# Moving table loads, takes and one transpose in the order of ScalarE and TensorE

### What is the reference?

```python
# block 0: attention, 16 heads of 16
xn = layer_norm(x, norm_w, norm_b)
att = softmax(einsum('bnhl,bmhl->bnmh', q, k) + mask, axis=2)
y = einsum('bnmh,bmhl->bnhl', att, v)
h = layer_norm(y, sb_norm_w, sb_norm_b) * (1 + scale) + shift
x = x + silu(h) @ out_w + out_b
# block 1: selective state space, 512 channels, 16 states
xn = layernorm(x) * (1 + scale) + shift
x_in, z = split(xn @ in_proj_w.T)
u = silu(causal_conv(x_in, taps=4) + conv_b)
dt_r, B, C = split(u @ x_proj_w.T, [64, 80])
dt = softplus(dt_r @ dt_proj_w.T + dt_proj_b)
# for each token t:
h = h * exp(dt_t * A) + (dt_t * u_t) * B_t
y_t = (h * C_t).sum(states)
y = (y + u * D_param) * silu(z)
x = x + gate * (y @ out_proj_w.T)
```

### What was edited?

Some entries of the tables of places are changed. The loads of the table with Tanh (`exp_and_others`) are placed by hand: behind the first inverse deviation of the middle stage, ahead of the wait of the first tanh of u, and ahead of the wait of the first tanh of z. The load for the softplus stands at k = 35 in place of 39, and x_dbl is taken at k = 36 in place of 38. All four normalisations of y stand at k = 3, the modulation at k = 6 to 8, and the takes of C2 and B2 at k = 3, that of C3 at 11. T4, the transpose of the probabilities of the fifth pair, is turned ahead of DT0 on TensorE and taken at k = 37 in place of 38.

```diff
-TURNED_AT = (9, 21, 24, 28, 38, 42, 48, 52)
-YR_AT, YZ_AT = 2, (3, 3, 4, 4)
-H_AT, TH_AT = (7, 7, 8, 8), (9, 10)
+TURNED_AT = (10, 21, 24, 28, 37, 42, 48, 52)
+YR_AT, YZ_AT = 2, (3, 3, 3, 3)
+H_AT, TH_AT = (6, 7, 7, 8), (9, 10)
...
-Q_AT, K_AT, C_AT = (58, 59), (61, 61), (1, 1, 5, 9)
+Q_AT, K_AT, C_AT = (58, 59), (61, 61), (1, 1, 3, 11)
...
-KEEP_AT = (53, 54)
+KEEP_AT, LOG_AT = (53, 54), 35
...
-XD_AT, SP_AT, B_AT = 38, (39, 40, 48, 50), (62, 63, 4, 5)
+XD_AT, SP_AT, B_AT = 36, (38, 40, 48, 50), (62, 63, 3, 5)
...
-    ... 7: ("XD", "S5"),
-    8: ("DT0", "T4", "DT1", "PV4", "T5"), ...
+    ... 7: ("XD", "S5", "T4"),
+    8: ("DT0", "DT1", "PV4", "T5"), ...
...
+            def with_tanh():
+
+                nc.scalar.preload_act_table_set("exp_and_others")
...
             def tanh_u(j, products, m):
+                if m == 0:
+                    with_tanh()
                 products.taken(act, f"U{m}")
...
                 if k == YR_AT:
                     with_log()
                     inverse_deviation(1, j * 2)
+                    with_tanh()
...
                     if k == THZ_AT[m]:
+                        if m == 0:
+                            with_tanh()
                         tanh_z(j, products, m)
                 if k == XD_AT:
                     take_xd(products)
+                if k == LOG_AT:
+                    with_log()
                 if k in SP_AT:
-                    if k == SP_AT[0]:
-                        with_log()
                     softplus(j, products, SP_AT.index(k))
...
             def start_cond():
                 act.wait_ge(cond_in, COND_LOADS)
+                with_tanh()
```

### What does the profiler show before the change?

The page is one execution under the profiler, slowest core; times in us unless marked ns, Lnnn a source line. Parts: engine busy times, 40 slices in busy tenths (PEclk is TensorE's granted clock), DMA queues, the critical chain, the costliest instruction groups (busy, mean ns, idle before and its releaser), DMA issues.

```text
span 2868.6 us, 38258 instructions
## 1 busy us (share of the span) xinstructions
PE 2024.0 (71%) x10696; PEld 939.6 (33%) x10696; DVE 2540.1 (89%) x3453; ACT 1630.9 (57%) x2901; POOL 2022.7 (71%) x1380
## 2 busy tenths in 40 slices
PE   5787686777768778676777778677676867766454
PEld 3543242332423334232333424234242333422111
DVE  1439999999899999999999999999999999999997
ACT  2456565655656466565646656565565656556542
POOL 0017785968768587776859778596876859688897
PEclk9788788888878778887878878778897877878765
DMA  3132224333323432323343232433242343323340
GB/s 119 32 95 61 63 63 97 96 82 79 87 54 81 96 96 67 95 66 74 81 96 93 69 75 54 91 96 90 75 93 54 71 96 88 82 74 89 88 105 13
DMA packets 166905, 227.86 MB, mean 79 GB/s; under 512 B 31089, under 2 KB 83217, under 8 KB 166738
## 3 DMA queue, kind: packets, MB, share of 16 engines
q1 hardware_dynamic: 163186, 222.43, 32.5%
q10 hardware_dynamic: 3552, 3.84, 0.4%
HBM read 175.24 MB, written 50.99 MB: 79 GB/s over the span
## 4 chain that ended last, share of the span: by engine, by line
POOL 38%; issue 33%; DVE 15%; PE 7%; ACT 5%; DMA 1%; POOLq 1%; DVEq 0%; SPq 0%; ACTq 0%
POOL bu L446 31%; DVE hp L884 6%; POOL hp L455 4%; DVE hp L893 3%; POOL xt L435 2%; POOL gate L468 1%; PE front L1018 1%; ACT da L621 1%; PE front L1050 1%; PE front L1046 1%; DVE pre L857 1%; DVE stats L793 1%; ACT z L512 1%; POOL stage L461 1%; PE front L1112 1%
## 5 line engine op out<-in xcount | busy, mean ns | idle before, releaser
L446 POOL TENSOR_TENSOR bu<-rep,b_rep 128x512 f32<-128x512 f32 x1024 | 1571.8, 1544 | 637.9 <-DVE hp L884 606.5
L884 DVE TENSOR_TENSOR_SCAN hp<-da,bu 128x512 f32<-128x512 f32 x1024 | 1235.0, 1211 | 145.1 <-ACT da L621 120.7
L621 ACT ACTIVATE da<-rep,a_col 128x504 f32<-128x504 f32 x1024 | 698.6, 685 | 493.6 <-DVE hp L884 472.1
L893 DVE TENSOR_TENSOR hp<-hp,c_rep 128x512 f32<-128x512 f32 x832 | 649.5, 782 | 0.0
L1127 PE MATMUL acc<-hp,sel_red 128*32 128x512 f32 x2048 | 367.1, 797 | 367.4 <-DVE hp L893 367.2
L1018 PE MATMUL front<-xm,w_in 128*128 128x512 f32 x512 | 305.3, 729 | 45.6 <-ACT stage L524 26.6
L455 POOL TENSOR_TENSOR hp<-hp,c_rep 128x512 f32<-128x512 f32 x192 | 255.4, 1330 | 0.0
L1127 PEld LDWEIGHTS acc<-hp,sel_red 128*32 128x32 f32 x2048 | 45.5, 122 | 558.1 <-DVE hp L893 305.9
L461 POOL TENSOR_TENSOR stage<-stage,u 128x512 f32<-128x512 f32 x64 | 102.6, 1603 | 155.0 <-DVE stage L877 155.0
L1012 PE MATMUL front<-ident,z 128*128 128x128 f32 x256 | 64.0, 416 | 170.6 <-ACT z L512 89.0
L1018 PEld LDWEIGHTS front<-xm,w_in 128*128 128x128 f32 x512 | 106.4, 230 | 213.8 <-issue 117.4
(11 more groups left out here) (113 smaller groups left out, 2954.9 us busy)
## 6 DMA issues: line engine op xcount, KB each, us to landing
rep<-staged SPq DMA_DIRECT2D x512, 256.0 KB, 6.2
staged<-stage SPq DMA_DIRECT2D x64, 512.0 KB, 3.9
xz<-in_x SPq DMA_DIRECT2D x16, 512.0 KB
xt<-in_x SPq DMA_DIRECT2D x16, 512.0 KB, 6.3
gate<-gate_rows SPq DMA_DIRECT2D x32, 256.0 KB, 3.9
x_rows<-xt SPq DMA_DIRECT2D x16, 512.0 KB, 4.8
x_keep<-x_rows SPq DMA_DIRECT2D x16, 512.0 KB, 4.6
out_x<-gate SPq DMA_DIRECT2D x16, 512.0 KB, 3.2
```

The costliest lines, as they stand in the source:

```text
L446: nc.gpsimd.tensor_tensor(bu[:, k % BU_RING], rep4[:, c % 2, 1, q], b_rep[:, g], ALU.mult).then_inc(bu_ready, 1)
L621: nc.scalar.activation(seqs(da[k % 2][:])[:, :, 1:T], seqs(rep4[:, c % 2, 0, q])[:, :, 1:T], ACT.Exp, scale=a_col[:, u:u + 1]).then_inc(da ...
L884: v.tensor_tensor_scan(hp[:, k % HP_RING], da[k % 2][:], bu[:, k % BU_RING], 0.0, ALU.mult, ALU.add).then_inc(scanned, 1)
L893: v.tensor_tensor(slot, slot, c_rep[:, k // QD % NG], ALU.mult).then_inc(ch_ready, 1)
```

### How long did it take before?

| | before |
|---|---|
| median of 3 runs | 2872.18 us |
| lowest and highest | 2865.97 and 2875.47 us |
| profiled execution: its time / its span | 2870.36 / 2868.6 us |
| VectorE (DVE) busy | 2540.1 us, 89% |
| TensorE (PE) busy | 2024.0 us, 71% |
| GpSimd (POOL) busy | 2022.7 us, 71% |
| ScalarE (ACT) busy | 1630.9 us, 57% |
| table loads on ScalarE | 99 of 1.28 us |
| mean granted clock of TensorE | 0.808 of full speed |

### What happened to the run time?

Run time went down by 1.6%.

The changed kernel takes 2824.86 us (median; 2820.38 to 2826.97) against 2870.43 us before: a ratio of 0.9839, 95% interval 0.9817 to 0.986, so 46 us less. The rows of the page of the profile, of the changed kernel: the busy times are nearly those of before, and the gain is idle time.

A forecast was written before the change was run, and what follows sets the result against it. The prediction took VectorE to bound the kernel, with only its waits for ScalarE's decays to win. 4.6 us a tile over 15 tiles, 69 us, less some 10 us of new waits, gave 2812 us, range 2786 to 2848 us.

The forecast's parts named there:

- VectorE bounds the kernel, and only its waits for the decays can be won: VectorE busy 2540.1 of 2868.6 us; only its waits for ScalarE's decay factors, about 8.4 us a tile, can be won.
- 2.3 us a tile at units 9, 2.3 us at unit 40, 0.3 us left: Late scan and SiLU product at 9: 2.3 us go; late scan at 40: about 2.3 us go, 0.3 us stay.
- The four normalisations in one step cost what they give back: Putting the four normalisations in one step costs about as much, 0.6 us, as they give back.
- The loads ahead of tanh of u and of z bring nothing: These table loads were behind waits on ScalarE that VectorE doesn't feel, so moving them gains nothing.
- New small waits take back 10 us: New small waits of VectorE behind the same engine, ScalarE, should take back some 10 us of the whole gain.
- 69 us over 15 tiles, less 10: 4.6 us a tile over the 15 tiles with a scan beside the middle stage; new waits take back some 10 us.
- A slower kernel, if ScalarE's wait for x_dbl, taken two units earlier, stalls the scan: In-order ScalarE waits for TensorE with decays behind it; a whole stall costs 36 us, 2908 us; chance of slower 0.06.

The follow-up runs named there:

- all eight kernels: The kernel before (2870.43 us), the changed kernel (2824.86 us) and the six kernels of the follow-up experiments (2808.03 to 2853.03 us).
- the late edits: Changed kernel with k = 2 to 11 put back as before, keeping k = 35 to 38 and the loads ahead of tanh of u and z: 2835.75 us.
- the early edits: Changed kernel with T4, x_dbl, the softplus and its load put back as before, keeping k = 2 to 11 and the tanh loads: 2832.84 us.

### Why was the prediction right, and which of its terms were off?

The main cause of the measured 46 us (2870.43 to 2824.86 us) is that VectorE no longer waits for ScalarE at two places in each tile. A tile is 64 scans, called units here and k in the tables. The places are the scan of unit 9 with the SiLU product behind it (1.57 and 0.72 us a tile), and the scan of unit 40 (2.50 us, of which 0.30 us stay, at unit 39). Each was shown by itself, against 2871.64 us of the kernel before measured beside it: with only the edits of units 35 to 38 (and the loads ahead of the tanh of u and of z) the kernel took 2835.75 us and the gaps of units 4 to 9 stood as before; with only those of units 2 to 11 (and the same loads) it took 2832.84 us, and the gap of unit 40 stood at 2.18 us.

Whether the loads or the moves did more is not settled. The table loads placed by hand, of 1.28 us each, brought 33 us alone (2838.97 us); the moves of takes, normalisations, x_dbl and T4 brought 15 us alone (2853.03 us). The two times make 48 us, near the 46 us of both, but the gaps overlap: either one alone closes the wait of 0.72 us ahead of the SiLU product (with the moves alone the products themselves take 0.6 us a tile longer), the loads alone bring units 39 and 40 from 2.69 to 1.31 us, and the moves alone close units 5, 9 and 40 as well. With the moves alone the time was lost again elsewhere, 1.21 us a tile of it at unit 39, where TensorE's granted clock was 0.80 to 0.85 in place of 1.00.

Point by point:

- *VectorE bounds the kernel, and only its waits for the decays can be won.* The first half held: its busy time hardly changed (2540.1 to 2537.2 us) while its idle time fell. The second was too narrow. The changed kernel with the scores S1 moved ahead of the output projection on TensorE takes 2808.03 us, and with TensorE kept busy ahead of a tile's last sum 2812.39 us; both win waits for TensorE.
- *2.3 us a tile at units 9, 2.3 us at unit 40, 0.3 us left.* The trace has them within 0.1 us: 2.29 us gone at unit 9, and 2.69 us at units 39 and 40 down to 0.30 us.
- *The four normalisations in one step cost what they give back.* Roughly: the gap at unit 5 (0.74 us) went, that at unit 4 grew by 0.27 us, and a new one of 0.38 us stands at unit 8.
- *The loads ahead of tanh of u and of z bring nothing.* The gap of 1.24 us at unit 30, behind the tanh of u, is the same in all eight kernels. The effect of these two loads alone was not tried. The wait of unit 25 (0.75 us before) is 0 to 0.16 us with the late edits, the early edits or the loads alone, all of which have these two loads moved, and 0.93 us with the moves alone, so that they may have brought something there.
- *New small waits take back 10 us.* This is the term that was mis-sized. Per tile, 3.6 us came back, 55 us over 15 tiles. The largest are 1.7 us at units 1 and 3 and 1.08 us at unit 14.
- *69 us over 15 tiles, less 10.* The 15 tiles gave 40.1 us, in place of 59: 6.3 us a tile (94 us) were closed and 3.6 came back. That 13 us was all the forecast of 2812 us missed by is in part luck, as two gains it did not count made up for most of what the 10 us lacked: the waits of units 5 and 25 went too (1.5 us a tile, 22 us), and 9.7 us came from the stages ahead of the first scan, where nothing was tried.
- *A slower kernel, if ScalarE's wait for x_dbl, taken two units earlier, stalls the scan.* ScalarE does wait 2.73 us for x_dbl at its new place (until 1308.14 us in the tile shown), but the decay of unit 37 behind it ends at 1310.31 us and its scan starts at 1313.12 us, and no scan there is late.

The 1.7 us at the tile's start are TensorE's clock, together with the earlier take of C2. Over the stretch from 1 us ahead of a tile's first scan to 5 us behind it, the mean granted clock was 0.62 to 1.00 in tiles 1 to 15 before, and 0.50 (1.2 GHz throughout, in place of 2.4) in 11 of these 15 in the changed kernel. The busy times of this stretch for one tile of the kernel before, then of the changed kernel:

```profile
1230.29:1236.29 6.00, 4.74 (x30) 1.82 (x22) 4.92 (x13) 5.18 (x9) 4.06 (x4) 1.00 1.06 218
```

```profile
1204.30:1210.30 6.00, 6.00 (x27) 2.50 (x28) 4.17 (x12) 4.49 (x7) 4.30 (x4) 0.50 1.06 211
```

The timeline of TensorE there, first before, then changed: the wait ahead of the last sum grew from 1.00 to 2.64 us, the sum behind it took 1.94 us in place of 1.07, and the scores S0 2.08 and 1.97 us. C2, in the row behind them, came too late for its take.

```profile
1229.97 1.07 PE L1127 MATMUL acc<-hp,sel_red 128*32 128x512 f32 x8 [1.00 <-DVE hp L893]
```

```profile
1204.24 1.94 PE L1137 MATMUL acc<-hp,sel_red 128*32 128x512 f32 x8 [2.64 <-DVE hp L903]
1206.10 2.08 PE L1056 MATMUL front<-mask_bias,sel_b 128*128 128x512 f32 x2
1208.11 1.97 PE L1060 MATMUL front<-kk,qh 32*64 32x128 f32 x16
1210.01 4.79 PE L1122 MATMUL front<-xd,sel_bc 96*128 96x512 f32 x6
```

With 1.88 us of products with zeros in that wait the clock stayed at 1.00 and both waits of VectorE were gone. The 1.14 us at unit 3 need the take too: with the late edits alone, C2 taken at unit 5, six tiles start at 0.50 and none has a wait at unit 3; with the early edits alone, C2 taken at unit 3, the clock is 0.97 to 1.00 in tiles 1 to 13 and there is none either. This part is shown. The Trainium skill (TensorE: Matmul & The Clock Gate, "What's actually happening") says that a gate sets the clock by how busy TensorE has been of late; the trace agrees, with 0.50 behind the wait of 2.64 us and 1.00 where it is filled. What tips the clock is not settled, though: with the late edits alone TensorE waited 2.63 us at the same place of one tile, ahead of a tile's start at 1.00, and in that kernel 6 of the 15 tiles start at 0.50.

The 1.08 us at unit 14 are the order of TensorE. In the changed kernel VectorE reaches the scores S1 sooner, while the output projection of the tile before (7.17 us) stands ahead of them; the timelines of TensorE and of VectorE:

```profile
1233.11 7.17 PE L1148 MATMUL yb<-w_op,yz 128*128 128x256 f32 x32
1240.12 1.02 PE L1056 MATMUL front<-mask_bias,sel_b 128*128 128x512 f32 x2
1241.07 1.09 PE L1060 MATMUL front<-kk,qh 32*64 32x128 f32 x16
```

```profile
1242.20 0.69 DVE L831 TENSOR_REDUCE smax<-front 128x8 f32<-128x512 f32 x1 [1.48 <-PE front L1060]
```

With S1 computed first the wait went and the kernel took 2808.03 us. The wait at unit 25 (0.75 us before, none in the changed kernel, 0.93 us with the moves alone) goes tile by tile with TensorE's clock. ScalarE stands there for a transpose of TensorE's. In the kernel before, the wait is nil in the 3 of 12 tiles in which the mean granted clock from 10 to 2 us ahead of that scan was 0.63, and 0.79 to 1.17 us in the 9 in which it was 0.51 to 0.57. What sets the clock there was not tried.

### What carries over to other kernels?

An in-order engine that is idle 40% of the time can still bound the one it feeds: look for what stands between a wait and the next piece that the bounding engine needs, and move it ahead of the wait. A table load was the easiest such piece here, as it waits for no other engine's work. When gaps are closed by reading them off one tile, add up the engines that the faster one will now catch up with (here TensorE's output projection), since gains at two places of one loop need not add: 36 and 39 us alone made 46 us together. Of the 29 us between, some 9 are the wait of unit 25, which both kernels lose and the sum counts twice, and some 21 the waits at units 1 and 3, 1.67 us a tile more than before in the changed kernel and 0.28 us in the other two together (estimates, from the waits a tile over 15 tiles).

### What did the runs show of the hardware?

- Work added to an engine made the kernel faster: two matmuls with zeros a tile on TensorE, 1.88 us, brought 14 us of the whole, because the granted clock at the tile's start stayed at 1.00.
- The clock also moves waits about within a tile. The last product of x_dbl took 1.10 us in the changed kernel and 2.01 us with the moves alone, and with it the wait at unit 39 changed between 0.30 and 1.40 us. A difference of 1 us a tile at one place is therefore not proof of what an edit there did.
- A table load took 1.28 us, and nothing more: in the timeline of ScalarE an activation ends at 1207.25, the load runs from 1207.26 to 1208.54, and the next activation starts at 1208.55. The Trainium skill (ScalarE: Activation LUTs, "What ACT_TABLE_LOAD costs") gives about 1283 ns for the load, with which the trace agrees, and about 1380 ns more for draining the engine, of which these rows show none; the measurement decides.
- A wait need not show as idle time. VectorE's SiLU product of h, the same instruction, took 1138 ns in the mean before, 895 ns in the changed kernel and 1416 ns with the load back ahead of its tanh. It waited for GpSimd: each of its executions over 0.7 us ends 0.55 us behind the end of a GpSimd operation that ran when it started, and the same holds of VectorE's product with C (666 ns in the median, 782 ns in the mean of the kernel before). With the moves alone the tanh had ended before the product started, so the load on ScalarE did not lengthen it by a wait for the tanh; what differs is where GpSimd stood when it started. So some of the 90% that VectorE is busy is time spent waiting for GpSimd, and no run here tried to win it.
